# Splitting the first weight group in 18 pieces on ScalarE and GpSimd during cross attention

## What was changed

ScalarE makes the high parts, GpSimd only the low ones. The 4608 columns are cut into 18 pieces of 256; ScalarE copies piece n at the end of unit step n + 2, and GpSimd subtracts it from the weights right behind, held back by a semaphore. The factor of `wo` is one column, `half_norm`, made by VectorE ahead of the units; GpSimd scales `wo` by it after the first piece. GpSimd starts when the group has landed, and no longer waits for the small tensors of the experts first.

```diff
...
+        PIECE = 256
+        wo_from = part_of_columns("wo")
+        pieces = range(GROUP_COLUMNS // PIECE)
+        first_piece_at = 2
+
+        def piece_at(t):
+
+            return t - first_piece_at if t - first_piece_at in pieces else None
+
+        def columns_of(ap, n):
+            return ap[:, n * PIECE:(n + 1) * PIECE]
...
         @block.scalar
...
+                n = piece_at(t)
+                if n is not None:
+                    if n == 0:
+                        act.wait_ge(group_loaded[0], 16)
+                    if n * PIECE == wo_from:
+                        act.wait_ge(s["wo_scaled"], 1)
+                    act.activation(columns_of(split[0], n), columns_of(staging[0], n), ACT.Copy).then_inc(s["piece_high_ready"], 1)
             over_units(step)
 
         @block.gpsimd
...
             pool.wait_ge(group_loaded[0], 16)
+            pool.wait_ge(s["half_norm_ready"], 1)
+            for n in pieces:
+                low, whole, high = columns_of(split[1], n), columns_of(staging[0], n), columns_of(split[0], n).bitcast(F32)
+                if n * PIECE >= wo_from:
+                    pool.wait_ge(s["wo_scaled"], 1)
+                pool.wait_ge(s["piece_high_ready"], n + 1)
+                pool.tensor_tensor(low, whole, high, ALU.subtract)
+                if n == 0:
+                    wo = part_of(staging[0], "wo")
+                    pool.tensor_scalar(wo, wo, half_norm[:, 0:1], None, ALU.mult).then_inc(s["wo_scaled"], 1)
             pool.wait_ge(s["others_loaded"], everything)
-            wo = part_of(staging[0], "wo")
-            pool.tensor_scalar(wo, wo, norm_w[:, 0:1], 0.5, ALU.mult, ALU.mult).then_inc(s["wo_scaled"], 1)
-            pool.wait_ge(s["wo_scaled"], 1)
-            for n, part in enumerate(PARTS):
-                high, low = (part_of(half, part) for half in split)
-                pool.tensor_copy(high, part_of(staging[0], part)).then_inc(s["part_high_ready"], 1)
-                pool.wait_ge(s["part_high_ready"], n + 1)
-                pool.tensor_tensor(low, part_of(staging[0], part), high.bitcast(F32), ALU.subtract)
 
             pool.tensor_tensor(e_sb["up_b"][:, :], e_sb["up_b"][:, :], rows[:, :], ALU.add).then_inc(s["bias_ready"], 1)
...
+            dve.wait_ge(s["norm_loaded"], 16)
+            dve.tensor_scalar(half_norm[:, :], norm_w[:, :], 0.5, None, ALU.mult).then_inc(s["half_norm_ready"], 1)
+            dve.wait_ge(s["half_norm_ready"], 1)
...
+def part_of_columns(name):
+    return PARTS[name][0]
...
```

More of the change, by code:

```diff
@@ L426, in attend @@
         rows = sb("rows", [P, D])
-        norm_w = sb("norm_w", [DV, 1])
+        norm_w, half_norm = sb("norm_w", [DV, 1]), sb("half_norm", [DV, 1])
         context = [sb(f"context{n}", [P, NP, BT, S]) for n in range(2)]
@@ L437, in attend @@
                  "others_loaded", "wo_scaled", "moments_ready", "eps_added", "rstd_done", "rows_ready", "rows_turned", "rows_high_ready",
-                 "rows_low_ready", "cost_ready", "bias_ready", "cleared", "part_high_ready", "direct_ready", "swapped", "keys_ready")
+                 "rows_low_ready", "cost_ready", "bias_ready", "cleared", "norm_loaded", "half_norm_ready", "piece_high_ready", "direct_ready", "swapped", "keys_ready")
         group_loaded = [sem(f"a_group_loaded{n}") for n in range(2)]
@@ L448, in attend @@
         turn_at = {20: 0, 24: 1, 30: 2}
-        everything = 16 * (2 + len(EXPERT_SMALL) + len(EXPERT_SPREAD))
+        PIECE = 256
[6 more added lines that the diff above has]
+            return ap[:, n * PIECE:(n + 1) * PIECE]
+        everything = 16 * (1 + len(EXPERT_SMALL) + len(EXPERT_SPREAD))
         @block.sync
         def _(sp):
-            sp.dma_start(norm_w[:, :], w["norm_w"].rearrange("(v o) -> v o", o=1)).then_inc(s["others_loaded"], 16)
+            sp.dma_start(norm_w[:, :], w["norm_w"].rearrange("(v o) -> v o", o=1)).then_inc(s["norm_loaded"], 16)
             sp.dma_start(mask[:, :], w["mask"]).then_inc(s["others_loaded"], 16)
@@ L472, in _ @@
             sp.wait_ge(s["others_loaded"], everything)
+            sp.wait_ge(group_loaded[0], 16)
             sp.wait_ge(group_loaded[1], 16)
```

## The program it belongs to

```python
x = x + xattn(layernorm(x), ctx_512, Wq, w_kc_q, w_kc_kv, W_qr, W_kr, Wo)   # scores, softmax, weighted sum, output projection
x = x + attn(layernorm(x), Wq, Wk, Wv, Wg, Ws, Wo, g_norm_weight)           # slot attention
x = x + ffn(layernorm(x), down_w, ..., e7_b2)                               # experts
# inside attn:
g = (hidden_states @ Wg).reshape(b, t, H, DV)
o = o * jax.lax.rsqrt(jnp.mean(jnp.square(o), axis=-1, keepdims=True) + EPS) * g_norm_weight
o = o * (g * jax.nn.sigmoid(g))
return o.reshape(b, t, VALUE_DIM) @ Wo
```

## Baseline

| | |
|---|---|
| median of 3 runs | 459.62 us (457.82 to 461.7) |
| the profiled execution's own time | 459.59 us |
| span of its slowest core, core 0 | 457.6 us |
| spans of the other cores | 450.7 to 456.4 us |
| mean granted TensorE clock, core 0 / all cores | 0.966 / 0.966 to 0.985 |
| busy in the span, core 0: TensorE / VectorE / ScalarE / GpSimd | 411.7 / 292.0 / 214.0 / 167.8 us |

### Its profile

One profiled execution on the slowest core, in us unless ns is written; L12 is line 12 of the kernel. 1 busy time (PEld: TensorE's weight loads), 2 busy tenths in 40 slices (PEclk: granted clock), 3 DMA queues, 4 the chain that ended last, 5 costly groups with the idle time before them and its releaser, 6 DMA issues. The chain is left out here.

```text
span 457.6 us, 8145 instructions; the slowest of 8 cores (450.7 to 457.6 us)
## 1 busy us (share of the span) xinstructions
PE 411.7 (90%) x2853; PEld 314.5 (69%) x2853; DVE 292.0 (64%) x642; ACT 214.0 (47%) x590; POOL 167.8 (37%) x168
## 2 busy tenths in 40 slices
PE   1899989859799989978999999999999986979996
PEld 1554434337566766746888988899999875647985
DVE  4257865838975868652467778777777777625242
ACT  3244334435544746442456555556555553416442
POOL 1176787651940020001355464455444443120000
PEclk9999999976959999999999999999999999989999
DMA  7944100019100000002200230040003000000001
GB/s 203 289 135 153 35 2 1 0 59 331 56 3 1 0 1 3 1 0 101 106 1 2 64 145 1 2 155 14 1 0 124 0 2 0 1 1 1 1 1 46
DMA packets 6155, 23.41 MB, mean 51 GB/s; under 512 B 2031, under 2 KB 3748, under 8 KB 5092
## 3 DMA queue, kind: packets, MB, share of 16 engines
q1 hardware_dynamic: 5828, 22.82, 14.6%
q10 hardware_dynamic: 288, 0.08, 0.1%
HBM read 22.37 MB, written 0.52 MB: 50 GB/s over the span
## 5 line engine op out<-in xcount | busy, mean ns | idle before, releaser
L825 POOL TENSOR_TENSOR group_low<-staging,group_high 128x512 fp32r<-128x512 f32 (+1 forms) x18 | 33.2, 1861 | 37.5 <-ACT group_high L1093 37.5
L510 PE MATMUL a_weight_ps<-ident,a_weights 128*86 128x128 f32 x192 | 31.0, 305 | 3.9 <-DVE a_weights_t L631 3.9
L300 PE MATMUL q_big_ps<-q_q_full,staging 128*96 128x512 f32 x64 | 30.8, 603 | 2.8 <-ACT q_q_full L212 1.5
L379 DVE TENSOR_TENSOR q_straight<-q_big_ps,q_crossed 96x512 f32<-96x512 f32 x32 | 20.5, 680 | 19.6 <-POOL q_crossed L250 19.5
L566 ACT ACTIVATE a_weights<-a_score_ps,a_peak 128x257 f32<-128x257 f32 x64 | 29.6, 469 | 6.9 <-DVE a_peak L626 6.7
L70 PE MATMUL s_vg_ps<-group_low,rows_high 128*128 128x512 f32 x64 | 28.0, 438 | 1.9 <-ACT s_values L1059 1.8
L250 POOL TENSOR_TENSOR q_crossed<-q_crossed,sin_q 96x1024 f32<-96x1024 f32 x10 | 23.6, 2360 | 16.6 <-ACT q_crossed L222 16.6
L510 PEld LDWEIGHTS a_weight_ps<-ident,a_weights 128*86 128x86 f32 x192 | 21.8, 134 | 10.4 <-issue 8.4
L626 DVE TENSOR_REDUCE a_peak<-a_score_ps 128x2 f32<-128x514 f32 x32 | 21.9, 686 | 10.8 <-PE a_score_ps L499 10.8
L1024 ACT ACTIVATE s_prob<-s_ok 128x256 f32<-128x256 f32 x16 | 6.7, 418 | 47.1 <-DVE s_ok L1154 47.1
L643 DVE TENSOR_SCALAR a_weights<-a_weights,a_inverse 128x257 f32<-128x257 f32 x64 | 27.9, 477 | 1.1
(11 more groups left out here) (253 smaller groups left out, 1194.1 us busy)
## 6 DMA issues: line engine op xcount, KB each, us to landing
staging<-in_slot_w SPq DMA_DIRECT2D x4, 2304.0 KB, 11.2
staging<-in_wq SPq DMA_DIRECT2D x4, 512.0 KB, 7.1
fold_w<-in_xwo_t SPq DMA_DIRECT2D x1, 2048.0 KB, 8.0
staging<-in_ffn_a SPq DMA_DIRECT2D x1, 1856.0 KB, 8.2
staging<-in_wkq SPq DMA_DIRECT2D x4, 384.0 KB, 6.8
staging<-in_ffn_b SPq DMA_DIRECT2D x1, 1344.0 KB, 6.4
staging<-in_ctx SPq DMA_DIRECT2D x2, 576.0 KB, 13.5
fold_w<-in_fold SPq DMA_DIRECT2D x1, 1024.0 KB, 11.1
```

Source lines behind the costliest of these rows:

```text
L300: last = pe.matmul(big_ps[h % 2][0:QC, c, :], wkq_raw[k % 2][:, j, c * QC:(c + 1) * QC], q_full[h % 2][:, :], start=True, stop=True)
L510: last = pe.transpose(weight_ps[0:LN, e, c * P:(c + 1) * P], weights[u % NW][:, e, c * LN:(c + 1) * LN], ident[:, :])
L825: pool.tensor_tensor(low, part_of(staging[m % 2], part), high.bitcast(F32), ALU.subtract).then_inc(low_ready[part], 1)
```

## On the chip

Slower: a run takes 0.57% more time than it did.

The changed kernel takes 462.21 us (median of 20 runs, lowest 459.58) against 459.29 us for the kernel before (20 runs, lowest 456.19). The ratio is 1.0057, with a 95% interval of 1.0032 to 1.0081: it became slower by 0.6%. Runs in which one die ran at a lower clock are left out of the ratio; the highest times, such as 514.74 us, are such runs. In the profiled execution (459.99 us) core 7 is the slowest, with a span of 458.1 us; the others take 453.9 to 455.5 us.

A forecast was written before the change was run, and what follows sets the result against it. The prediction took TensorE as the engine to feed, starved by VectorE while GpSimd splits the first group; 459.6 us less 7.8 regained plus 2 for the pieces' delays gave 453.8 us, range 449.5 to 458.5.

The forecast's parts named there:

- a gain of over 1%: Whole kernel: faster by over 1% given chance 0.57, within 1% 0.34, slower by over 1% 0.09.
- The split starves VectorE and through it TensorE: First group's split on GpSimd: VectorE's scalings take 1006 ns against 352, TensorE goes hungry; 7.8 us to be had.
- 6.5 of the 7.8 us: After the hungry stretch: TensorE's 13.53 us at clock 0.52 would be 7.0 at full clock; idle time adds 1.3 us.
- The pieces cost about 5.3 us of clashes and ScalarE 7 us: Eighteen units: low parts delay VectorE 5.3 us over some 45, mostly idle time; ScalarE gains 7.0; 2 us charged.
- The sum: Whole kernel: 459.6 us less 7.8 regained plus 2 for both delays gives 453.8 us.
- The strongest way to the other side: ScalarE's copy between exponentials: units grow 0.39 us, 7.0 in all, TensorE's clock falls; 466.6 us; over 1% slower: 0.09.

## Review

### Why the prediction was wrong

453.8 us was forecast, with a range of 449.5 to 458.5 and a gain of over 1% as the likeliest; 462.21 us was measured, 0.6% slower than before.

**The main cause of the slowdown** is the order of GpSimd's work. The bias addition and the root for the layer norm of the first rows stand behind the split in its program. Before, the split was over at 126 to 134 us and the root was made as soon as its rows were there; spread over eighteen units, the split ends at about 163 to 168 us, and VectorE, which needs the root in just that unit, waited 2.2 us for it, and TensorE 2.8 us. TensorE's clock then fell to half for about 7 to 10 us. Between the second and third addition to x (rows are projected and added to it four times in the stage) the mean core took 31.6 us instead of 25.45. With the bias and root alone moved forward, behind the eleventh of the eighteen pieces, that interval was 25.43 us again and the kernel took 454.43 us, 0.988 of the kernel before.

Step by step:

- *The split starves VectorE and through it TensorE, and 7.8 us can be had there.* Right in the main, too large for the mean core. From the first keys to the first addition the profiled core (core 0) went from 45.69 to 35.90 us and the mean core from 43.02 to 36.30, 6.7 us less; the half clock that core 0 had between 124 and 138 us is gone. The wide range before (40.12 to 45.69 us) also shows that core 0, from which the term was read, was the worst of the eight. The forecast put 6.5 of the 7.8 us down to the clock. Before, core 6 kept its full clock through the split and still needed 40.12 us, 3.8 more than the mean core after; so a good part of the loss came without a fallen clock.
- *The pieces cost about 5.3 us of clashes and ScalarE 7 us, mostly in idle time, so 2 us in all.* Too much. From the first to the second addition every core took 23.67 us without pieces and 23.67 with eight of them: they cost nothing that shows, although a piece takes GpSimd 0.73 us and ScalarE 0.42, more than the 0.6 and 0.39 forecast. The 5.3 us carried a rate over from a GpSimd that ran without pause; held back by ScalarE's copy, a piece falls where VectorE reads PSUM, and the scalings stay at 352 ns. The Trainium skill says on the page "SBUF — State Buffer", section "SBUF: two separate sides", that VectorE and GpSimd share one pair of SBUF ports, and that of a GpSimd instruction and one of VectorE that uses this pair, whichever starts first holds it for its whole length. The traces agree: 1006 ns for a scaling beside a GpSimd without pause, 352 ns where the pieces and scalings alternate.
- *The sum: 459.6 - 7.8 + 2.* Here the prediction failed. It held only what the change does to the busy time of engines, and had no term for what comes later on the two engines that were relieved or loaded: 6.2 us for the root behind the last piece, and 1.5 us on the mean core (up to 3.6 more than the longest before) for VectorE's new wait at the head of the stage. Both were to be read in the diff: the loop stands ahead of the bias, and three lines on VectorE stand ahead of the first unit. With these 7.7 us the sum is 461.5 us; that this is so near to 462.21 is partly luck, as the gain was taken 1.1 us too large for the mean core and the pieces 2 us too dear.
- *That wait at the head was not in the forecast at all.* VectorE, which now halves the norm weight ahead of the units, waited for its load of 0.5 KB, which took 1.9 to 5.3 us to land on the eight cores. With the halving alone put on GpSimd, the first keys came 1.43 to 1.86 us into the stage on every core, and the kernel took 458.17 us, 4.0 less. The Trainium skill says on the page "DMA: Bandwidth & Descriptors", section "Latency and other measured facts", that the fixed cost of a transfer is about 2 us and that the latency of HBM, its main part, grows with load. The lower end of what was measured agrees; that the longer landings come from load was not tried.
- *The strongest way to the other side: every unit grows by ScalarE's copy of 0.39 us, and the time is 466.6 us.* The side was right, the mechanism was not: no unit grew between the first and the second addition, and with the pieces kept and the bias and root moved, none did between the second and the third.

With both waits taken away the kernel takes 451.69 us, 0.984 of the kernel before (0.9783 to 0.9899), 2.1 us below the forecast, which is about the sum without its 2 us for the pieces. The 7.8 us, read from the slowest core, came back on the slowest: the longest stage of a core fell from 112.65 to 104.62 us, and that of the mean core by 6.7 us.

### What to carry to other kernels

Work spread over a pipeline has an end as well as a rate: ask what stands behind it in the same engine's order, in which unit that is needed, and put it between the pieces once its inputs are there. A wait, however small its load, does not belong on the engine that starts the first unit; give it to one that needs the value only later. When a term is read from one core, look at the other cores too, and charge a short stall of TensorE with what its clock loses afterwards.

### What the runs showed of the hardware

- A hole of 2.8 us in TensorE's work, with 7.85 us of work in the 8.6 us ahead of it, was followed by 9.6 us at half clock on core 7 (0.50, so 1.2 GHz), although TensorE was busy in all of them. The other cores had the same hole and about 7 or 10 us at half clock behind it. With a wait of 0.46 us at the same place the clock stayed at 1.00.
- GpSimd's multiplication of 128x1024 values by a column takes 2.85 to 2.86 us in the changed kernel, with one operation; the kernel before multiplied the same values by the column and by 0.5 in one instruction, in 1.12 to 1.27 us, and the changed kernel itself takes 1.12 to 1.13 us for the form with two operations in its later groups of weights. Two operations were the faster form. It was off the path here, and why was not looked into.
